# New step orders, one set of sums for two norms, and two residual inner products moved into the last attention turn

## What was changed

Both orders of the turns are new, and so is the first plan's. The second norm of the feed-forward part, that of the already normalised row, no longer has sums of its own: with v the variance of the row, the first factor is r1 = rsqrt(v + 1e-5) and both norms together are rb = rsqrt((1 + 1e-12) v + 1e-17), so the second factor alone is (v + 1e-5) r1 rb. In the turns both factors are applied one after the other, in the feed-forward part rb is applied at once. The inner products of residual groups 4 and 5 run in the last turn (steps ri), unbiased, into buffers that were v_nat and k_nat; ScalarE applies their gelu, in place, in the feed-forward part. The columns of groups 0 to 3 are loaded in the last turn, no longer at the start of the feed-forward part. The two groups behind the experts keep their place, but their bias, and the experts' rows, are added ahead of their outer products' end, and the loads and stores of the last rows have new orders.

```diff
+def both_variances(nc, link, small, n, wide, both_at, eps, second_eps):
+    v = small[:, 4 * wide:4 * wide + n]
+    nc.vector.tensor_scalar(small[:, 4 * wide + both_at:4 * wide + both_at + n], v, 1.0 + second_eps, second_eps * eps,
+                            ALU.mult, ALU.add)
+    link(nc.vector.tensor_scalar(v, v, eps, None, ALU.add))
...
 TURN_ORDER = """
...
+    S0 v.1.0 E0 v.1.1 P0 k.1.0
+    S1 v.1.2 rt.1 k.1.1 T0 k.1.2 k.1.3 E1 next_norm.stats P1 v.1.3
+    S2 vr.1.0 vr.1.1 V0 vr.1.2 vr.1.3 ffn_norm.x1 kn.1.0 T1 E2 kn.1.1 kn.1.2 P2
+    S3 q.1.0 V1 kn.1.3 q.1.1 q.1.2 q.1.3 T2 E3 kr.1.0 kr.1.1 v.2.0 v.2.1 P3 v.2.2 kr.1.2 kr.1.3 rt.2 V2 ffn_norm.scale_y
+        T3
+    S4 k.2.0 k.2.1 k.2.2 V3 E4 P4 out.0.0
+    S5 v.2.3 k.2.3 E5 out.0.1 P5 T4 kn.2.0 kn.2.1
+    S6 kn.2.2 V4 kn.2.3 vr.2.0 vr.2.1 ffn_norm.y E6 P6 T5
+    S7 vr.2.2 vr.2.3 q.2.0 V5 q.2.1 kr.2.0 kr.2.1 E7 T6 v.3.0 q.2.2 next_norm.0 kr.2.2 kr.2.3 v.3.1 q.2.3 P7 V6 v.3.2
+        ffn_base rt.3 T7 ffn_norm.rows
+    S8 k.3.0 at.0 E8 next_norm.1 P8 k.3.1 k.3.2 V7 k.3.3 at.1
+    S9 v.3.3 out.1.0 E9 T8 kn.3.0 kn.3.1 gates P9 kn.3.2 kn.3.3 gating.shift
+    S10 vr.3.0 vr.3.1 E10 P10 T9 out.1.1 V8 gating.exp vr.3.2 vr.3.3
+    S11 q.3.0 kr.3.0 kr.3.1 q.3.1 E11 kr.3.2 kr.3.3 P11 T10 gating.choose q.3.2 q.3.3 xt.0 V9 xt.1
+    S12 k.0.0 V10 next_x E12 v.0.0 prefix T11 next_bias v.0.1 gating.locate P12
+    S13 feats.0 k.0.1 V11 out.2.0 E13 T12 P13
+    S14 feats.1 out.2.1 E14 P14
+    S15 v.0.2 V12 T13 q.0.0 feats.2 v.0.3 V13 gating.slots E15 q.0.1 T14 k.0.2 q.0.2 dispatch.0.4 logits.0 logits.1 P15
+        T15 R.shift V14 dispatch.4.8 R.exp R.scale k.0.3 q.0.3 V15 out.3.0 out.3.1
...
 LAST_ORDER = """
...
+    v.1.0 v.1.1 v.1.2 v.1.3 ffn_norm.x1
+    S0 E0 k.1.0 P0 k.1.1
+    S1 rt.1 k.1.2 T0 E1 P1 vr.1.0 vr.1.1
+    S2 V0 k.1.3 vr.1.2 vr.1.3 T1 kn.1.0 E2 kn.1.1 P2 kn.1.2
+    S3 kn.1.3 v.2.0 q.1.0 q.1.1 V1 E3 kr.1.0 kr.1.1 q.1.2 q.1.3 P3 T2 kr.1.2 kr.1.3 ffn_norm.scale_y v.2.1 V2 T3
+    S4 k.2.0 v.2.2 E4 P4 rt.2
+    S5 V3 k.2.1 k.2.2 out.0.0 E5 P5 T4 v.2.3 k.2.3
+    S6 vr.2.0 vr.2.1 out.0.1 E6 ffn_norm.y T5 kn.2.0 V4 P6 vr.2.2 vr.2.3 ffn_base
+    S7 kn.2.1 kn.2.2 kn.2.3 q.2.0 V5 q.2.1 kr.2.0 kr.2.1 v.3.0 q.2.2 E7 ffn_norm.rows kr.2.2 kr.2.3 T6 q.2.3 P7 v.3.1 V6
+        rt.3
+    S8 T7 k.3.0 E8 P8
+    S9 at.0 k.3.1 k.3.2 k.3.3 at.1 v.3.2 E9 P9 V7 v.3.3 T8
+    S10 kn.3.0 kn.3.1 out.1.0 gates gating.shift T9 gating.exp vr.3.0 vr.3.1 out.1.1 E10 V8 kn.3.2 kn.3.3 P10
+    S11 vr.3.2 vr.3.3 V9 gating.choose T10 q.3.0 E11 kr.3.0 kr.3.1 q.3.1 q.3.2 kr.3.2 kr.3.3 P11 q.3.3 prefix
+    S12 V10 E12 T11 gating.locate gating.slots P12 V11
+    S13 E13 out.2.0 P13
+    S14 T12 out.2.1 V12 T13 ri.0 E14 V13 ri.1 P14 dispatch.0.4
+    S15 dispatch.4.8 T14 ri.2 E15 V14 P15 ri.3 ri.4 T15 out.3.0 V15 ri.5 ri.6 out.3.1 ri.7
...
-    return v[0:2] + feats + v[2:3] + [("logits", 0), ("logits", 1), ("R", "shift"), ("R", "exp"), ("R", "scale")] + v[3:4] + k + q
+    return v + feats + k + [("logits", 0), ("logits", 1), ("R", "shift")] + q + [("R", "exp"), ("R", "scale")]
...
+def kept_buffers(nc, A):
+
+    if "kept" not in A:
+        A["kept"] = ExitStack()
+        A["hidden"] = [A["kept"].enter_context(nc.sbuf_tensor(f"hidden{i}", [P, W * 256], F32)) for i in range(2)]
+        A["known_cols"] = A["kept"].enter_context(nc.sbuf_tensor("known_cols", [P, W * 256], F32))
+        A["a_cols"] = A["kept"].enter_context(nc.sbuf_tensor("a_cols", [P, TOK], F32))
+    return A["hidden"], A["known_cols"], A["a_cols"]
...
         turn(TURNS - 1, last_banks(), False)
+        sp.wait_ge(at_stored, 16 * (TURNS - 1))
+        for i in range(2):
+            sp.dma_start(v_re[:, i * TOK:(i + 1) * TOK], at_dram[i + 1]).then_inc(known_loaded, 16)
         sp.wait_ge(mlp_loaded, 32)
-        sp.wait_ge(at_stored, 16 * TURNS)
+        sp.wait_ge(known_loaded, 32)
...
+                elif kind == "ri":
+                    r, c = divmod(step[1], 4)
+                    if c == 0:
+                        full(act, banks, (("vr", 3, 3), ("kr", 3, 3))[r])
+                        act.wait_ge(own_loaded, it * 768 + 768)
...
-                    layer_norm_stats(nc, norm_link, x, bn, ln_small, PART, 1e-5, ffn_var, WIDE_LN)
+                    layer_norm_stats(nc, norm_link, x, bn, ln_small, PART, 0.0, ffn_var, WIDE_LN)
                 elif part == "scale y":
-                    dve.wait_ge(ffn_var, it * 2 + 1)
+                    _, rstd, _, b, v = (ln_small[:, i * WIDE_LN:i * WIDE_LN + PART] for i in range(5))
+                    dve.wait_ge(ffn_var, it + 1)
+                    both_variances(nc, norm_link, ln_small, PART, WIDE_LN, BOTH, 1e-5, 1e-12)
                     layer_norm_scale(nc, norm_link, ln_small, WIDE_LN, WIDE_LN)
+                    norm_link(nc.vector.tensor_tensor(b, v, rstd, ALU.mult))
+                    norm_link(nc.vector.tensor_tensor(b, b, ln_small[:, WIDE_LN + BOTH:WIDE_LN + BOTH + PART], ALU.mult))
                 elif part == "y":
                     dve.wait_ge(rows_free, it + 1)
                     layer_norm_rows(nc, ln_small, y, x, PART, WIDE_LN).then_inc(y_ready, 1)
-                elif part == "of y":
-                    dve.wait_ge(y_ready, it + 1)
-                    layer_norm_stats(nc, norm_link, y, bn, ln_small, PART, 1e-12, ffn_var, WIDE_LN)
-                elif part == "scale rows":
-                    dve.wait_ge(ffn_var, it * 2 + 2)
-                    layer_norm_scale(nc, norm_link, ln_small, PART, WIDE_LN)
                 else:
+                    second = ln_small[:, 3 * WIDE_LN:3 * WIDE_LN + PART].unsqueeze(2).to_broadcast([P, PART, D])
                     dve.wait_ge(base_ready, it + 1)
-                    layer_norm_rows(nc, ln_small, y, y, PART, WIDE_LN).then_inc(rows_ready, 1)
+                    nc.vector.tensor_tensor(yr[:, :, 0:D], yr[:, :, 0:D], second, ALU.mult).then_inc(rows_ready, 1)
...
+                elif kind == "ri":
+                    r, c = divmod(step[1], 4)
+                    if step[1] == 0:
+                        pe.wait_ge(mlp_loaded, 32)
+                    nc.tensor.matmul(free_bank(step, ("at", 1)), residual_weights(x_sb)[0][:, c * P:c * P + P],
+                                     a_cols[:, r * 512:r * 512 + 512], start=True, stop=True).then_inc(work_full, 1)
...
-    AHEAD = 6
-    KNOWN = GRP - 2
+    KEPT = (4, 5)
+    AHEAD = 4
+    O_AHEAD = len(KEPT) + AHEAD
     H_BANKS = CH
     O_BANKS = 2
     PIECES = 8
-
+    LATE = (GRP - 2, GRP - 1)
+    READ_ORDER = LATE + tuple(range(GRP - 2))
+    STORE_ORDER = (LATE[0], 0, 1, 2, LATE[1], 3, 4, 5)
...
-        sp.dma_start(a_t[:, 0:512], at_dram[1, :, 0:512]).then_inc(at_in[0], 16)
-        sp.dma_start(a_t[:, 512:TOK], at_dram[1, :, 512:TOK]).then_inc(at_in[1], 16)
         sp.dma_start(res_b2[:, :], A["res_output_b"].rearrange("(a d) -> a d", a=1).to_broadcast([P, D])).then_inc(mlp_in, 16)
-        for i in range(1, TURNS - 1):
-            sp.dma_start(a_t[:, i * TOK:(i + 1) * TOK], at_dram[i + 1]).then_inc(at_in[i + 1], 16)
         sp.dma_start(b2[:, :], A["output_b"].rearrange("(a e) d -> a (e d)", a=1).to_broadcast([P, E * D])).then_inc(b2_in, 16)
 
...
-        for i in range(PIECES):
+        for i in READ_ORDER:
             sp.dma_start(mg[:, t * i:t * i + t, :],
                          moe[0:TILES * P, :].rearrange("(p t) d -> p t d", t=TILES)[:, t * i:t * i + t, :]).then_inc(moe_in[i], 16)
-        for i in range(PIECES):
-            sp.wait_ge(fin, i + 1)
+        for nth, i in enumerate(STORE_ORDER):
+            sp.wait_ge(fin, nth + 1)
             sp.dma_start(out.rearrange("b (t p) d -> p (b t) d", p=P)[:, t * i:t * i + t, :],
                          rg[:, t * i:t * i + t, 0:D]).then_inc(stored, 16)
...
+        def res_bias(c):
+            return cols[:, c_rb1 + c:c_rb1 + c + 1]
+
+        def kept_gelu(k):
+            for c in range(CH):
+                h = h_t[k][:, c * 512:c * 512 + 512]
+                nc.scalar.activation(h, h, GELU, bias=res_bias(c)).then_inc(kept_done, 1)
+
+        def res_gelu(g, chunks=range(CH)):
+            if chunks[0] == 0 and g < 2:
+                act.wait_ge(o_full, 2 * g + 2)
+            gelu_steps(act, g * CH, g % 2, res_bias, chunks)
+
+        nc.scalar.activation(warm[:, :], ident[:, 0:1], GELU)
         act.wait_ge(vecs_full, 1)
         nc.scalar.copy(cols[:, :], ps_l[:, 0:VEC]).then_inc(vecs_done, 1)
         act.wait_ge(vecs_done, 1)
-        res_gelu(0)
-        res_gelu(1)
-        res_gelu(2, chunks=range(2))
+        kept_gelu(0)
+        kept_gelu(1)
+        res_gelu(0, range(2))
         for n in range(2):
             act.wait_ge(t_full, n + 1)
-            g = KNOWN + n
-            nc.scalar.activation(a_t[:, g * 512:g * 512 + 512], ps_t[:, n * 512:n * 512 + 512], ACT.Identity,
+            nc.scalar.activation(late_t[:, n * 512:n * 512 + 512], ps_t[:, n * 512:n * 512 + 512], ACT.Identity,
```

(192 more changed lines are left out.)

13 lines of the change are left out of this document (2 added, 11 removed).

## The program it belongs to

```python
def L0(x):                                  # x: (8, 512, 128), float32
    x = x + attention(layernorm(x, eps=1e-5))
    return x + moe(layernorm(x, eps=1e-5))

def attention(x):   # 16 heads of 64, buckets of 8 tokens
    # heads 0-3: a bucket attends to itself and its two neighbours
    # heads 4-15: a bucket attends to itself and to a mixture of buckets, whose weights are
    #   R = softmax(relu(sums of a bucket's q and k @ sort_w))
    return concat_of_heads @ w_out + b_out

def moe(residual):
    a = layernorm(residual, eps=1e-12) * attn_nw + attn_nb   # input is already normalised once
    expert, share, slot = top1_gate(a @ wg, capacity=512)    # 8 experts, slots by running count
    y = gelu(a[chosen] @ inter_w[e] + inter_b[e]) @ output_w[e] + output_b[e]
    r = gelu(a @ res_inter_w + res_inter_b) @ res_output_w + res_output_b
    coef = softmax(a @ res_coef)
    return r * coef[:, :1] + share * y * coef[:, 1:] + residual
```

## Baseline

| | before |
|---|---|
| time, median of 3 | 752.73 us (752.07 to 755.17) |
| profiled execution: its time, its span | 759.77 us, 757.7 us |
| TensorE matmul busy (PE) | 684.7 us, 90% |
| VectorE busy (DVE) | 456.6 us, 60% |
| ScalarE busy (ACT) | 386.4 us, 51% |
| mean granted TensorE clock | 0.96 |

### One profiled run, no edit

How to read it: one execution, slowest core, us unless ns; L and a number is a source line. 1 busy time by engine, 2 the same in 40 slices (tenths; PEclk the granted TensorE clock), 3 DMA queues, 4 the chain that set the end, 5 groups by cost and what they waited for, 6 DMA issues and landing times. The chain is left out here.

```text
span 757.7 us, 24937 instructions
## 1 busy us (share of the span) xinstructions
PE 684.7 (90%) x10294; PEld 505.6 (67%) x10294; DVE 456.6 (60%) x1330; ACT 386.4 (51%) x682; POOL 112.7 (15%) x159
## 2 busy tenths in 40 slices
PE   3889989998999999989989999879987879999993
PEld 2556758676676677766757677547774767677763
DVE  4386766755866677567676675586555737432224
ACT  6557554653665555537555645535644317444440
POOL 8300011004001010040010103110004000405460
PEclk9999999999999999999999999979998969999997
DMA  8285343214244234124251233520234413133217
GB/s 247 41 260 132 83 120 80 64 57 101 50 120 107 64 85 113 34 70 112 74 151 35 68 100 86 125 86 1 59 112 114 114 41 132 32 126 110 97 56 221
DMA packets 86858, 73.55 MB, mean 97 GB/s; under 512 B 7606, under 2 KB 79964, under 8 KB 86620
## 3 DMA queue, kind: packets, MB, share of 16 engines
q1 hardware_dynamic: 84444, 67.15, 33.5%
q0 software_dynamic: 2304, 4.81, 1.8%
HBM read 28.40 MB, written 25.84 MB: 72 GB/s over the span
## 5 line engine op out<-in xcount | busy, mean ns | idle before, releaser
L744 ACT COPY q_diag<-work 64x512 f32<-64x512 f32 x128 | 74.2, 580 | 27.4 <-PE work L1205 25.8
L1205 PE MATMUL work<-xn_cur,w_qkv 128*128 128x512 f32 x160 | 85.2, 653 | 0.6 <-DVE r_exp L841 0.6
L1197 PE MATMUL work<-w_qkv,xn_turned 128*128 128x256 f32 x256 | 73.8, 426 | 5.4 <-ACT v_nat L689 2.2
L1449 ACT ACTIVATE h_t<-ps_h,cols 128x512 f32<-128x512 f32 x64 | 43.7, 687 | 55.8 <-PE ps_h L1605 55.8
L1131 PEld LDWEIGHTS ps_so<-p_t,vals 64*64 64x64 f32 x3072 | 51.5, 138 | 28.3 <-issue 27.1
L1256 PE MATMUL work<-w_out,att_t 128*128 128x128 f32 x512 | 66.9, 287 | 0.8 <-ACT att_t L781 0.7
L1256 PEld LDWEIGHTS work<-w_out,att_t 128*128 128x128 f32 x512 | 63.2, 200 | 5.9 <-DVE gates_a L241 2.4
L1131 PE MATMUL ps_so<-p_t,vals 64*64 64x32 f32 x3072 | 57.0, 223 | 8.9 <-issue 8.9
L1197 PEld LDWEIGHTS work<-w_qkv,xn_turned 128*128 128x128 f32 x256 | 50.2, 208 | 21.3 <-issue 7.9
L689 ACT COPY v_nat<-work 128x512 f32<-128x512 f32 x64 | 37.3, 586 | 49.1 <-PE work L1197 44.0
L877 DVE TENSOR_TENSOR s_masked<-ps_so,mask_quad 128x512 f32<-128x512 f32 x48 | 33.1, 689 | 47.3 <-PE ps_so L1085 47.2
(11 more groups left out here) (255 smaller groups left out, 1206.0 us busy)
## 6 DMA issues: line engine op xcount, KB each, us to landing
vals<-v_nat SPq DMA_DIRECT2D x192, 64.0 KB
sorted_values<-v_re SPq DMA_DIRECT2D x48, 256.0 KB, 4.2
vals<-sorted_values SPq DMA_DIRECT2D x24, 512.0 KB, 4.9
vals<-v_nat SPq DMA_DIRECT2D x48, 80.0 KB
disp<-keys SPq DMA_DIRECT2D x1, 2112.0 KB, 8.8
xe_all<-disp SPq DMA_DIRECT2D x8, 264.0 KB, 4.3
x_sb<-in_x_dram SPq DMA_DIRECT2D x4, 512.0 KB, 7.3
moe<-keys SPq DMA_DIRECT2D x1, 2048.0 KB, 14.6
```

The source lines that it names most:

```text
L744: ins = nc.scalar.copy(view(q_diag, 64 * j, 64, n * 1024 + j * HALF, [[64, 2 * GROUPS], [1, HALF]]), src[64 * j:64 * j + 64, :].rearrange( ...
L1197: last = nc.tensor.matmul(w[:, h * 256:h * 256 + 256], xn_turned[:, (2 * n + h) * P:(2 * n + h) * P + P], view(w_qkv, 0, P, 2048 + c * 256 ...
L1205: nc.tensor.matmul(free_bank(step, *xt(c, n)), w_qkv[:, o:o + P], tokens[:, part * 512:part * 512 + 512], start=True, stop=True).then_inc( ...
L1449: nc.scalar.activation(h_t[i][:, c * 512:c * 512 + 512], ps_h[:, c * 512:c * 512 + 512], GELU, bias=bias(c)).then_inc(h_done, 1)
```

## A guess before measuring

The prediction took TensorE to bound the kernel nearly everywhere. From 752.7 us it took 5 (feed-forward front), 3.7 (end) and 3 (turns), and added 1 (inner products in the last turn): 742.0 us, between 733.0 and 749.0.

## Timing with the edit

Faster: a run takes 4.7% less time than it did.

| | before | after |
|---|---|---|
| time, median of the runs | 752.69 us (752.07 to 755.17) | 717.62 us (716.15 to 718.9) |
| ratio | | 0.9534 (0.9493 to 0.9574) |
| profiled execution: its time, its span | 759.77 us, 757.7 us | 718.9 us, 717.2 us |
| profiled execution: mean granted TensorE clock | 0.96 | 0.985 |

The kernel is 35 us faster. The profiled execution of before ran 7 us above its median, so the two spans differ by 40.5 us.

The account below looks back on a forecast made before the run.

Parts of the forecast that it names:

- the term for the new orders and the shorter norm in the turns: In all turns: new orders and shorter second norm recover part of some 17 us of loop-turn idle; 3 us gained.
- The terms outside the orders: Feed-forward front 5 us and end 3.7 us gained, less 1 us charged for inner products in the last turn.
- The move of two inner products out of the feed-forward part: Front of the feed-forward part: about 11 us taken off, but TensorE waits for staged rows; 5 us gained.
- The end: End of the feed-forward part: six of eight additions and one residual-sum pass leave the last product's tail; 3.7 us gained.
- The residual products in the last turn: Last turn: about 7 us more TensorE work at full clock, mostly hidden by idle time and higher clock; 1 us charged.
- The shorter norm off the path: In the turns: VectorE's shorter norm is mostly off the path; counted within the 3 us for all turns.
- The rival, that rewritten orders place waits badly at 4 us a turn: Four turns: badly placed waits, 4 us more per turn, eat all gain, about 757 us; chance of slower 0.04.

## Review

### Why the prediction was wrong

The time fell by 35 us to 717.6; forecast were 10.7 us and a time of 742, and 717.6 lies below the range's lower end of 733.

**The main cause is the new orders of the steps.** With the new orders and the shorter norm put into the old kernel, and the residual products left where they were, the kernel took 724.9 us (ratio to before 0.9684, 0.96 to 0.9768), which by this ratio is some 24 of the 35 us (18 to 30). The shorter norm alone took 752.8 us (ratio 1.0025, 0.9984 to 1.0066). Taken back in the changed kernel, the old loop order with the old first plan cost 15.5 us and the old last order 13.8 us (18.4 and 17.0 us by the ratios to the kernel before that was measured beside them). Whether the new orders would give as much with the old norm, no run shows.

**The step that failed** is the term for the new orders and the shorter norm in the turns. The prediction counted 3 us for it, and it gave some 24 us. The 3 us were a part of some 17 us of idle time in the loop turns. Three things were wrong with it:

- It sized the term by the loop turns alone, though it had itself read 4.8 us of idle time in the last 20 us of the last turn. That turn idled 19.5 of its 148 us before, nearly as much as the three loop turns with 21.5 us (not 17); after, it idles 5.1 of 131 us. In the four turns idle time fell from 41.0 to 14.7 us.
- In this term it took TensorE's busy time as fixed, though for the residual products it reckoned with a higher clock. Busy time in the turns fell from 541.9 to 530.3 us, and after it holds some 7 us of residual products more (one group's four took 3.44 us at full clock in the feed-forward part, and there are two). TensorE's busy time ahead of the turns rose by 3.5 us, as VectorE's first step there, from which the turns are counted, now comes 3.1 us later. With this counted in, the matmuls that stayed took some 15 us less; in the whole kernel the same records took 684.7 us before and 670.8 us after. By the granted clock of the profiled executions, TensorE ran at the lower level, 1.2 GHz, for about 47 us of the turns before and for 5 us after. The execution of before ran 7 us above the median, so some of the 47 us is likely peculiar to it. In the last turn before, it was granted 0.79 on average between 496 and 520 us; it had stood still for 2.0 us just ahead of that stretch, and did for 2.4 us in it. The stretch in the profile of before:

```profile
496.00:520.00 24.00, 21.18 (x304) 14.11 (x302) 18.86 (x56) 10.54 (x19) 2.52 (x2) 0.79 0.15 45
```

- It took a small share of idle time, 3 of 17 us, as what an order can recover. Nearly two thirds were, 26.3 of 41.0 us.

The Trainium skill (TensorE: Matmul & The Clock Gate, "A second HAM failure mode: psum-queue depth-cycling") tells of a TensorE that goes round its PSUM banks, idles briefly between groups and swings between its two clock levels. The kernel before agrees with it: it goes round three work banks, idled for 41.0 us of the turns and held about 47 us at the lower level. But with all pairs put together the changed kernel idled as much, 42.0 us in the turns, and only some 12 us of them were granted the lower clock; which waits bring it down is left open.

**How an order costs TensorE time.** One rule was shown. The mixtures by bucket come in pairs of jobs that take two of three work banks, so a second pair directly behind the first waits until the copies have emptied a bank: 0.88 us at the first such place. With all pairs put together again, and nothing else changed, the kernel took 744.7 us instead of 717.6, with 28 waits of 23.9 us in all at these jobs, where the changed kernel had about 1 us. The reverse does not hold: the old orders with pairs pulled apart took 753.8 us (ratio 1.0018). Their waits at these jobs fell from 16.9 to 9.8 us, but a projection now waited for the same copies, 5.9 us, and the values steps waited 10.0 us (8.9 before). What the old orders lost is spread over pairs, values, first scores and projections; no single edit of them was shown to recover it.

**What held.** The terms outside the orders came to 7.7 us in the forecast (5 and 3.7 less 1). From the kernel with the new orders and the shorter norm alone to the whole change it was 7.3 us by the medians (724.9 to 717.6) and 11 us by the ratios. That the medians come so close is in part luck, as the parts hold effects that were not forecast.

- The move of two inner products out of the feed-forward part was worth less than their time, as forecast, because the indirect stores and the load of the first expert's rows became the limit. Forecast: 5 us, with a wait for the staged rows. Measured: from TensorE's first instruction of that part to the first expert's transposes it was 45.8 us and became 40.4 us, with a wait of 4.8 us, and the slots were known 5 us earlier in that part. Not forecast: right behind that wait a group of outer products took 5.25 instead of 3.7 us at a granted clock of 0.66, and the experts' stretch grew by 2.4 us (65.4 to 67.8), so some 3 us were left of the 5.4.
- The end: forecast were 3.7 us, as six of the eight additions of experts' rows would no longer stand behind the last product. Five left that place. From TensorE's last product to the end it took 12.0 us before and 8.9 us after, 3.1 us less. Not forecast: the load of the experts' last rows, which landed at 705.4, and VectorE's additions behind it now set the end; TensorE's last product ended at 708.28, and VectorE took it up at 709.39.
- The residual products in the last turn: forecast 1 us, as idle time and a higher clock would hide most of their 7 us. Without them the last turn took 129.8 us, with them 131.0 us; its idle time fell from 9.5 to 5.1 us and its granted clock rose from 0.97 to 0.99.
- The shorter norm off the path: it gave nothing alone.
- The rival, that rewritten orders place waits badly at 4 us a turn, did not come; putting the pairs together shows that an order can cost that much, 27 us in the kernel.

### What to carry to other kernels

TensorE at 90% busy can still hide a large loss: before an order of work is called nearly full, add up its idle time in every stage, the one with an order of its own above all, and read the granted clock beside it, since matmuls at half clock count as busy (the same records took 684.7 us busy before and 670.8 us after). Where jobs take several banks of a small ring, put work of another kind between two such jobs. Judge an order as a whole: in the one edit of the old orders that was tried, waits taken out at some steps came back at others.

### What the runs showed of the hardware

The granted clock and the sum of idle time do not go together as simply as expected. In the profiled executions, the turns of the kernel before idled for 41.0 of 583 us and held about 47 us at 1.2 GHz. Those of the kernel before with its pairs pulled apart idled for 39.6 of 574 us and held about 26 us. Those of the changed kernel with its pairs put together idled for 42.0 of 576 us, 23.9 us of it in 28 waits of at most 1.5 us, and held about 12 us.
